# The first tile's products made chunk by chunk between the first scans, and its dx behind them

## What was changed

VectorE makes tile 0's first products in four sets of four instructions, one set for each chunk of 128 channels: chunks 0 and 1 ahead of scan 0, chunk 2 behind scan 0, chunk 3 behind scan 1. Before it was one set for chunk 0 and one for the other three. The dx of tile 0 moves from ahead of scan 0 to behind chunk 3. TensorE waits for each chunk by itself (`first_rest_ready` at 1, 2 and 3). The rest of the order is as it was.

```diff
--- before.py
+++ after.py
@@ -655,7 +655,7 @@
                     pe.wait_ge(prod_ready, products_by_act(n))
                 elif first_by_dve(v.i, v.j) and v.j == 0:
 
-                    pe.wait_ge(first_rest_ready, 1)
+                    pe.wait_ge(first_rest_ready, v.c)
                 at_least(pe, h_ready, k - 1)
                 for r in range(Q):
                     last = transpose(bx_ps[:, k % 2, r * P:(r + 1) * P], prod_sb[:, n % RP, r, v.c * P:(v.c + 1) * P])
@@ -821,20 +821,21 @@
                 nc.vector.tensor_tensor(dx_sb[:, t % IT, :], bank(t), x_in[:, t % 2, :], ALU.mult
                                         ).then_inc(dx_ready, 1)
 
-            def first_products(t):
-
-                dve.wait_ge(dT_ready, t + 1)
-                dve.wait_ge(x_loaded[t % 2], 16 * (t // 2 + 1))
+            def first_products(t, chunks, done):
+
                 n = LANE_NO[t, t]
                 if n >= RP:
                     dve.wait_ge(bx_ready, max(UNIT_NO[i, C - 1, j] for (i, j), no in LANE_NO.items() if no == n - RP) + 1)
-                for d, done in (((0, P), first_ready), ((P, D), first_rest_ready)) if t == 0 else (((0, D), first_ready),):
-                    d = slice(*d)
-                    for r in range(Q):
-                        s = Q * (t % IT) + r
-                        last = nc.vector.scalar_tensor_tensor(prod_sb[:, n % RP, r, d], bank(t)[:, d], pr_sb[:, t % PRING, R + s:R + s + 1],
-                                                              x_in[:, t % 2, d], ALU.mult, ALU.mult)
-                    last.then_inc(done, 1)
+                d = slice(chunks[0] * P, (chunks[-1] + 1) * P)
+                for r in range(Q):
+                    s = Q * (t % IT) + r
+                    last = nc.vector.scalar_tensor_tensor(prod_sb[:, n % RP, r, d], bank(t)[:, d], pr_sb[:, t % PRING, R + s:R + s + 1],
+                                                          x_in[:, t % 2, d], ALU.mult, ALU.mult)
+                last.then_inc(done, 1)
+
+            def dT_and_x(t):
+                dve.wait_ge(dT_ready, t + 1)
+                dve.wait_ge(x_loaded[t % 2], 16 * (t // 2 + 1))
 
             def expand_mask():
                 dve.wait_ge(mask_in, 16)
@@ -897,8 +898,9 @@
 
             expand_mask()
             softplus_end(0)
-            first_products(0)
-            delta_x(0)
+            dT_and_x(0)
+            for c in range(2):
+                first_products(0, range(c, c + 1), first_ready if c == 0 else first_rest_ready)
 
             for k in range(END):
                 if k < NU:
@@ -908,16 +910,23 @@
                     dve.wait_ge(bx_ready, k + 1)
                     nc.vector.tensor_tensor_scan(h_sb[:, k % RH, :], flat(a_sb[:, v.group % RA, v.n, :, :]),
                                                  bx_ps[:, k % 2, :], 0.0, ALU.mult, ALU.add).then_inc(h_ready, 1)
+
                 if k == 0:
+                    first_products(0, range(2, 3), first_rest_ready)
                     softplus_end(1)
                 if k == 1:
-                    first_products(1)
+                    first_products(0, range(3, 4), first_rest_ready)
+                    delta_x(0)
+                if k == 1:
+                    dT_and_x(1)
+                    first_products(1, range(C), first_ready)
                     delta_x(1)
                 for t in projected("softplus_end", k):
                     softplus_end(t)
                 for t in projected("delta_x", k):
                     if first_by_dve(t, t):
-                        first_products(t)
+                        dT_and_x(t)
+                        first_products(t, range(C), first_ready)
                     delta_x(t)
                 for t in finishing("z3_stats", k):
                     z3_stats(t)
```

## The computation

```python
def _L0_attn_ref(x, W_dbc, b_dbc, W_dt, b_dt, A_log, D):
    A = -jnp.exp(A_log)
    deltaBC = x @ W_dbc.T + b_dbc
    delta_lo = deltaBC[..., :DT_RANK]
    Bmat = deltaBC[..., DT_RANK:DT_RANK + D_STATE]
    Cmat = deltaBC[..., DT_RANK + D_STATE:]
    delta = jax.nn.softplus(delta_lo @ W_dt.T + b_dt)
    deltaA = jnp.exp(delta[..., None] * A)
    BX = delta[..., None] * Bmat[:, :, None, :] * x[..., None]
    _, hs = jax.lax.associative_scan(_scan_combine, (deltaA, BX), axis=1)
    y = jnp.einsum('blds,bls->bld', hs, Cmat) + D * x
    return y
...
x = _layernorm(x + _L0_attn_ref(x, ...), axis=-1)
x = _layernorm(x + _L0_xattn_ref(x, ctx_2048, mask_BxS2_bk0), axis=-1)
x = _layernorm(x + _L0_ffn_ref(x, L0_ffn_factors, L0_ffn_bias), axis=-1)
```

## Baseline

| what | value |
|---|---|
| median of three runs | 473.23 us (472.26 to 474.36) |
| profiled execution's own time | 473.79 us |
| its span in the trace | 472.0 us |
| PE (TensorE matmul) busy | 436.8 us, 93% |
| DVE (VectorE) busy | 408.6 us, 87% |
| ACT (ScalarE) busy | 395.5 us, 84% |
| POOL (GpSimd) busy | 371.6 us, 79% |
| mean granted TensorE clock | 0.995 |
| chain that ended last | PE 65%, DVE 22%, ACT 5%, issue 5% |

### One profiled run, no edit

The page is one execution under the profiler, slowest core; times in us unless marked ns, Lnnn a source line. Parts: engine busy times, 40 slices in busy tenths (PEclk is TensorE's granted clock), DMA queues, the critical chain, the costliest instruction groups (busy, mean ns, idle before and its releaser), DMA issues.

```text
span 472.0 us, 8730 instructions
## 1 busy us (share of the span) xinstructions
PE 436.8 (93%) x3204; PEld 361.9 (77%) x3204; DVE 408.6 (87%) x577; ACT 395.5 (84%) x758; POOL 371.6 (79%) x340
## 2 busy tenths in 40 slices
PE   8588799989999999999999999999999999989685
PEld 8477799978787878888787878788887777776442
DVE  4879888898999998999999999989999999997543
ACT  3988998999999999989899999989899978785321
POOL 3867699896979798897979797997979797969210
PEclk9999999999999999999999999999999999999999
DMA  6683647210323231312223232312122212130201
GB/s 196 219 294 94 223 136 267 113 46 23 135 70 135 67 135 48 127 49 76 108 69 135 68 135 68 135 46 101 58 69 90 67 68 69 44 112 1 89 16 51
DMA packets 20315, 47.82 MB, mean 101 GB/s; under 512 B 2673, under 2 KB 3153, under 8 KB 18610
## 3 DMA queue, kind: packets, MB, share of 16 engines
q1 hardware_dynamic: 19698, 46.68, 28.6%
q10 hardware_dynamic: 576, 0.59, 0.4%
HBM read 42.94 MB, written 4.33 MB: 100 GB/s over the span
## 4 chain that ended last, share of the span: by engine, by line
PE 65%; DVE 22%; ACT 5%; issue 5%; POOL 1%; DMA 1%; POOLq 0%; SPq 0%; DVEq 0%; ACTq 0%
PE bx_ps L581 17%; PE y_ps L581 16%; DVE h_sb L909 14%; PE at_ps L732 9%; PE at_ps L581 4%; PE pj_ps L581 3%; PE pj_ps L607 3%; PE pj_ps L624 3%; PE pj_ps L699 3%; DVE prod_sb L835 2%; PE at_ps L716 2%; ACT a_sb L472 2%; ACT prod_sb L486 1%; PE y_ps L732 1%; DVE st_sb L845 1%
## 5 line engine op out<-in xcount | busy, mean ns | idle before, releaser
L418 POOL TENSOR_TENSOR h_sb<-h_sb,C_sb 128x512 f32<-128x512 f32 x256 | 321.1, 1285 | 29.3 <-DVE h_sb L909 28.9
L909 DVE TENSOR_TENSOR_SCAN h_sb<-a_sb,bx_ps 128x512 f32<-128x512 f32 x256 | 303.6, 1208 | 13.6 <-PE bx_ps L581 9.9
L472 ACT ACTIVATE a_sb<-delta_sb,A_sb 128x508 f32<-128x508 f32 (+3 forms) x304 | 188.7, 640 | 0.0
L486 ACT ACTIVATE prod_sb<-dx_sb,pr_sb 128x512 f32<-128x512 f32 x240 | 169.7, 710 | 1.0 <-PE bx_ps L581 1.0
L581 PE MATMUL bx_ps<-ident_sb,prod_sb 128*128 128x128 f32 x1024 | 157.0, 276 | 12.6 <-DVE h_sb L909 9.5
L581 PEld LDWEIGHTS bx_ps<-ident_sb,prod_sb 128*128 128x128 f32 x1024 | 118.1, 141 | 62.3 <-issue 35.7
L581 PE MATMUL y_ps<-ident_sb,h_sb 128*128 128x128 f32 x1024 | 153.2, 273 | 0.1
L581 PEld LDWEIGHTS y_ps<-ident_sb,h_sb 128*128 128x128 f32 x1024 | 119.8, 141 | 0.8 <-issue 0.5
L389 POOL TENSOR_TENSOR rstd_sb<-ve_sb,mhalf_sb 128x1 f32<-128x1 f32 x48 | 26.5, 554 | 59.2 <-DVE ve_sb L851 59.2
L732 PE MATMUL at_ps<-F_sb,x2T_sb 128*128 128x512 f32 x96 | 49.1, 593 | 0.0
L845 DVE BATCH_NORM_STATS2 st_sb<-at_ps 128x6 f32<-128x512 f32 x24 | 16.7, 697 | 14.3 <-PE at_ps L716 8.3
(11 more groups left out here) (135 smaller groups left out, 408.4 us busy)
## 6 DMA issues: line engine op xcount, KB each, us to landing
C_sb<-c_spread SPq DMA_DIRECT2D x13, 1024.0 KB, 4.7
delta_sb<-in_factors SPq DMA_DIRECT2D x32, 256.0 KB, 4.5
xT_in<-in_xT SPq DMA_DIRECT2D x16, 256.0 KB, 5.0
x_in<-in_x SPq DMA_DIRECT2D x16, 256.0 KB, 5.2
ctxT_in<-in_ctxT SPq DMA_DIRECT2D x14, 256.0 KB, 3.4
ctx_in<-in_ctx SPq DMA_DIRECT2D x14, 256.0 KB, 2.7
out<-o_sb SPq DMA_DIRECT2D x14, 256.0 KB, 2.2
C_sb<-c_spread SPq DMA_DIRECT2D x2, 768.0 KB, 4.4
```

Of the source, the lines that this page charges most:

```text
L418: nc.gpsimd.tensor_tensor(h, h, C_sb[:, v.i % 2, v.n, :], ALU.mult).then_inc(hc_ready, 1)
L472: nc.scalar.activation(a_sb[:, g % RA, 0:n, r, 1:], delta_sb[:, c, lanes(i)[0]:lanes(i)[-1] + 1, 1:], ACT.Exp, scale=A_sb[:, c, s:s + 1]). ...
L486: nc.scalar.activation(prod_sb[:, n % RP, r, :], dx_sb[:, j % IT, :], ACT.Copy, scale=pr_sb[:, j % PRING, R + s:R + s + 1]).then_inc(prod_ ...
L909: nc.vector.tensor_tensor_scan(h_sb[:, k % RH, :], flat(a_sb[:, v.group % RA, v.n, :, :]), bx_ps[:, k % 2, :], 0.0, ALU.mult, ALU.add).the ...
```

## A guess before measuring

Until the third state-space step a chain through VectorE, ScalarE and TensorE was taken to bound the kernel, not one busy engine. Scan 3's delay of 2.4 us was added to 473.2, giving 475.7 us, range 474.2 to 477.6.

## On the chip

About level: a run takes 0.45% more time than it did.

The kernel after took 475.63 us (median of 17 runs, 473.93 to 479.09) against 473.23 us before (17 runs, 471.61 to 474.94). The ratio is 1.0045, with a 95% interval of 1.003 to 1.0061: slower by 1.4 to 2.9 us.

A forecast was written before the change was run, and what follows sets the result against it.

The forecast's parts named there:

- The predicted path: From VectorE to ScalarE: dx of tile 0 ends at 21.6 instead of about 17.5 us, ScalarE waits, scan 3 comes 2.4 late.
- this work (1.2 us): On VectorE: the 384-wide products become three sets of 1.1 us, 3.3 us in place of about 2.1.
- The mis-sized term: On ScalarE: it stands still for dx until about 21.7 us, 4 us later, ahead of the decays of scans 2 and 3.
- slack: Ahead of scan 3: its decays ended at 22.85 us and it started near 24.6, so 1.75 us of delay is absorbed.
- a copy by ScalarE that TensorE waits for: Ahead of scan 3: counted into its delay of about 2.4 us; no size of its own was given.
- the sixteen products: On VectorE, tile 0's first products: 4.4 us from 13.68 us, counted into the end of dx at 21.6 us.
- The step that nothing gives the delay back: From tile 2's Abs at 28.59 us the chain runs on unchanged, so the whole 2.4 us stays in the time.
- the way to end not slower: ScalarE's idle 2.29 us before tile 2's Abs takes up late dx, earlier scan 0 pays for extra products: 473.3 us.
- The gain that the change aims at: On VectorE: scan 0 starts behind two chunks, near 15.9 instead of 17.42 us.

## Review

### Why the prediction was right, and what it left out

The prediction was 475.7 us; 475.63 was measured. The ratio of 1.0045 lies just within half a per cent, to which the prediction gave 0.43, and not in slower, to which it gave 0.52; the interval, 1.003 to 1.0061, holds the border.

Main cause: the change makes the first two unit steps on VectorE longer and moves dx (delta times x of tile 0) behind them; so scan 3, on which the third tile's projection and everything later hangs, comes 2.4 us late (scans are counted from 0). The predicted path was: dx late, ScalarE held in its order, scan 3 late. It carries 1.90 of these 2.40 us; but 0.99 us of them are lost even with dx in its place, and the other 0.50 us come from TensorE's clock, which the prediction did not have. The landmarks below are the Abs of the third tile (ScalarE's first step of its softplus, at 28.59 us before) and the norm statistics of VectorE at 90 and 441 us, in traces aligned at the start of the first products:

- **1.0 us: four short product sets instead of one short and one long.** They took 4.11 us (2.08, 1.01 and 1.02) where 3.15 us stood before, 0.96 us more. With dx put back ahead of scan 0 and TensorE kept busy by additional matmuls, so that of the change only this was left, with the projection and the load of tile 2 that wait for the last chunk, all landmarks stood 0.98 to 0.99 us late, VectorE had no wait between the products and scan 5, and the kernel took 474.50 us against 473.21. The prediction counted this work (1.2 us), but only as a part of dx's delay; it did not say that it is lost even with dx in its place.
- **0.9 us: dx behind both scans, by way of ScalarE's order.** The prediction said that ScalarE, which takes dx for the next step's products and makes these ahead of the decays (the factors a scan reads) of scans 2 and 3, would stand still until 21.7 us; it stood 3.48 us and went on at 21.06, on a start 0.30 us earlier. With TensorE kept busy and all else as changed, the landmarks were 1.89 to 1.90 us late, and scan 3 waited for its decays. With three sets of decays moved ahead of these products as well, dx as late as ever, they were 0.98 to 0.99 us late: the difference is 0.91 us. Late dx alone, with the products in two sets as before, made the kernel 0.90 us slower (474.09 us against 473.19). The Trainium skill, page Perfetto Trace Analysis, section Tensor Engine Instruction (MATMUL, LD_WEIGHTS), says that the execution queues of ScalarE, VectorE and GpSimd, unlike TensorE's, are strictly first-in, first-out. The traces agree: decays that needed nothing of dx stood 3.48 us behind products that did.
- **0.5 us: TensorE at half clock.** This the prediction did not see. TensorE waited 2.09 us for tile 1's delta and 2.18 us for dx, with 0.66 us of work between; inside the second wait, near 19.7 us, the granted clock fell to 0.50, that is 1.2 GHz, and stayed there to 26.5 us. Scan 3 waited 0.71 us for its transposes, which ended behind its decays. With 17 additional matmuls in the two waits the clock stayed full and scan 3 came 0.50 us sooner. This part is shown in the traces alone; the medians, 475.48 and 475.63 us, do not resolve it.

The split between the last two depends on the order in which they are taken out: with dx put back first, the landmarks came from 2.40 to 1.74 us late, and the full clock then brought them to 0.99. So dx is worth 0.66 to 0.91 us and the clock 0.50 to 0.75.

The mis-sized term: ScalarE's delay was put at 4 us, of which 1.75 us would be slack, leaving 2.4 with a copy by ScalarE that TensorE waits for. Measured, ScalarE was 3.57 us late, and its path alone brought 1.9 us. 0.29 us of the difference lie in the sixteen products: the prediction counted 1.1 us for each set of four, 4.4 in all, but the next instruction starts before a set has ended, and the four sets took 4.11. And the copy held nothing at full clock, where scan 3 waited for its decays; only at half clock did the transposes behind it end last. So the total was hit partly by luck: an effect that was left out made good terms that were too large.

The step that nothing gives the delay back held: in the profiled executions the delay was 2.40 us at 31 us and at 92 us and 2.36 us at 443 us. ScalarE's later wait for TensorE, named as the way to end not slower, shrank from 2.29 to 1.24 us and took up nothing: the Abs behind it waits for TensorE, whose projection stands behind scan 3.

The gain that the change aims at is there and pays nothing back: scan 0 starts 1.66 us sooner. But scan 2 stands behind the same VectorE queue, now a microsecond longer. With dx put back and TensorE kept busy scan 0 still came 1.07 us sooner, and the landmarks were late by the whole of the added product work.

### What to carry to other kernels

Cutting a producer into pieces started its first consumer sooner here, and paid nothing, because the queue as a whole got longer. So look at when the engine is through with all of the interleaved work (here scan 3), and not at when it starts on the first. Before an operation is moved back, find every engine that waits for it and what stands behind that wait in its order, though it does not need the operation at all. Where single runs spread by more than the effect, align two traces at a common early instruction and compare the same instruction far later: a shift that stays constant for 350 us is a measurement.

### What the runs showed of the hardware

- In the changed kernel TensorE's granted clock fell with no pause in this stage longer than 2.2 us: near 19.7 us, 0.7 us into the second of two waits of 2.09 and 2.18 us with 0.66 us of matmuls between. With dx late and the products in two sets it fell near 17.1 us, behind a wait of 1.45 us and in one of 1.05. The kernel before had waits of 1.45 and 1.65 us in the same place and kept its clock. At the lower level the transposes into `bx_ps` took 417 ns instead of 273 (medians from 22 to 28 us, after and before). The Trainium skill, page TensorE: Matmul & The Clock Gate, section What's actually happening, says that the low clock is the default and that activity lifts it; the runs agree as far as they go: 17 matmuls whose results nobody reads kept it full, and in the changed kernel it rose again near 26.5 us, behind the matmuls that began at 21.17.
- It fell once more behind 441 us in four of the seven traces (0.50 from 448 to 450 us in the kernel before) and not in three (1.00 with TensorE's early waits filled). From one statistics row to the next (441.09 to 452.24 us before, 442.56 to 452.15 with these waits filled) 11.15 us passed with the fall and 9.59 without, and the other five traces show the same two lengths within 0.01 us: 1.56 us. The single runs of the kernel before spread over 3.33 us; how much of that the fall makes up is not shown.
- A product instruction on VectorE, bank to buffer, took about 0.26 us from start to start for 128 columns (1.02 us for four) and 0.66 us for 512 (2.63 us for four), so a quarter of the columns took two fifths of the time.
